# The tail of a two-layer residual kernel: finish steps for two blocks at once, a subtraction moved to GpSimd, and another order of work on TensorE and ScalarE

**Profile.** How to read it: one execution, slowest core, us unless ns; L and a number is a source line. 1 busy time by engine, 2 the same in 40 slices (tenths; PEclk the granted TensorE clock), 3 DMA queues, 4 the chain that set the end, 5 groups by cost and what they waited for, 6 DMA issues and landing times.

```text
span 1139.2 us, 14893 instructions
## 1 busy us (share of the span) xinstructions
PE 1125.6 (99%) x4955; PEld 922.1 (81%) x4955; DVE 800.9 (70%) x1186; ACT 651.2 (57%) x1170; POOL 266.2 (23%) x363
## 2 busy tenths in 40 slices
PE   8999999999999999999999999999999999999997
PEld 5788888888888888888888888888888888877775
DVE  6967767667676776666766677767677687657756
ACT  6756655555555555555555555555555566545663
POOL 7511612133241202120212111111112143202100
PEclk9999999999999999999999999999999999999999
DMA  5100100001000000000000000000000011000002
GB/s 160 56 28 28 47 23 15 29 28 28 29 28 28 28 28 28 29 28 29 28 28 29 28 28 29 23 16 19 28 28 29 28 56 56 28 1 28 1 1 75
DMA packets 38637, 36.70 MB, mean 32 GB/s; under 512 B 3232, under 2 KB 38560, under 8 KB 38560
## 3 DMA queue, kind: packets, MB, share of 16 engines
q1 hardware_dynamic: 37744, 35.21, 9.6%
q10 hardware_dynamic: 816, 0.52, 0.1%
HBM read 33.63 MB, written 2.10 MB: 31 GB/s over the span
## 4 chain that ended last, share of the span: by engine, by line
PE 94%; DVE 2%; issue 0%; ACT 0%; DVEq 0%; ACTq 0%
PE acc L1115 11%; PE acc L1117 11%; PE acc L1116 11%; PE v_ps L1115 8%; PE v_ps L1117 8%; PE v_ps L1116 8%; PE e_ps L1117 6%; PE e_ps L1116 6%; PE e_ps L1115 6%; PE g_ps L1117 5%; PE g_ps L1115 5%; PE g_ps L1116 5%; DVE x_nat L1025 1%; PE e_ps L1190 0%; PE g_ps L1237 0%
## 5 line engine op out<-in xcount | busy, mean ns | idle before, releaser
L1115 PE MATMUL acc<-h_hi,wd_hi 128*128 128x512 f32 x576 | 225.4, 391 | 0.0
L1117 PE MATMUL acc<-h_lo,wd_hi 128*128 128x512 f32 x576 | 224.2, 389 | 0.0
L1116 PE MATMUL acc<-h_hi,wd_lo 128*128 128x512 f32 x576 | 224.1, 389 | 0.0
L622 ACT ACTIVATE silu<-g_ps 128x512 f32<-128x512 f32 x144 | 86.2, 598 | 224.8 <-PE g_ps L1117 224.8
L616 ACT ACTIVATE v_ps<-g_ps 128x512 f32<-128x512 f32 x144 | 83.9, 583 | 188.5 <-PE g_ps L1117 188.4
L880 DVE TENSOR_TENSOR gate<-e_ps,v_part 128x512 f32<-128x512 f32 x144 | 99.4, 691 | 119.8 <-PE e_ps L1117 119.0
L898 DVE SCALAR_TENSOR_TENSOR v_ps<-silu,gates,v_ps 128x512 f32<-128x512 f32 x144 | 108.7, 755 | 93.2 <-PE v_ps L1117 91.9
L1115 PE MATMUL v_ps<-xs_hi,wq_hi 128*128 128x512 f32 x432 | 168.5, 390 | 2.3 <-DVE up L885 1.7
L1117 PE MATMUL v_ps<-xs_lo,wq_hi 128*128 128x512 f32 x432 | 168.1, 389 | 0.0
L1116 PE MATMUL v_ps<-xs_hi,wq_lo 128*128 128x512 f32 x432 | 168.1, 389 | 0.0
L468 POOL TENSOR_TENSOR wd_hi<-raw_d,zero 128x256 fp32r<-128x256 f32 x80 | 54.7, 683 | 424.4 <-PE acc L1117 422.3
(11 more groups left out here) (187 smaller groups left out, 1906.8 us busy)
## 6 DMA issues: line engine op xcount, KB each, us to landing
raw_d<-in_L_cond_Wd SPq DMA_DIRECT2D x35, 256.0 KB, 3.6
raw<-in_L_cond_Wg SPq DMA_DIRECT2D x34, 256.0 KB, 2.6
raw<-in_L_cond_Wu SPq DMA_DIRECT2D x34, 256.0 KB, 3.1
out_x<-x_nat SPq DMA_DIRECT2D x8, 256.0 KB, 2.1
x_nat<-in_x SPq DMA_DIRECT2D x7, 256.0 KB, 5.5
raw<-in_L_cond_Sg SPq DMA_DIRECT2D x5, 256.0 KB, 2.7
raw<-in_L_cond_Su SPq DMA_DIRECT2D x5, 256.0 KB, 2.9
raw_d<-in_L_cond_Sd SPq DMA_DIRECT2D x5, 256.0 KB, 3.8
```

The source lines that it names most:

```text
L622: nc.scalar.activation(silu0[:, i % 2, :], g_ps[:], ACT.Silu).then_inc(silu0_done, 1)
L1115: nc.tensor.matmul(ps, w_hi, a_hi, start=start, stop=False, skip_group_check=True)
L1116: nc.tensor.matmul(ps, w_lo, a_hi, start=False, stop=False, skip_group_check=True)
L1117: return nc.tensor.matmul(ps, w_hi, a_lo, start=False, stop=stop, skip_group_check=True)
```

**Starting point.**

- median of 3 runs: 1140.45 us (1140.44 to 1140.49)
- profiled execution, its time: 1140.93 us
- its span: 1139.2 us
- PE / PEld busy: 1125.6 / 922.1 us
- DVE / ACT / POOL busy: 800.9 / 651.2 / 266.2 us
- tail, 1115 to 1120 us, busy: PE 4.18, DVE 4.55, ACT 2.78, POOL 0.00 us
- 1120 to 1125: PE 5.00, DVE 3.63, ACT 3.92, POOL 0.00 us
- 1125 to 1130: PE 3.80, DVE 3.70, ACT 1.99, POOL 0.00 us
- 1130 to 1135: PE 4.33, DVE 4.58, ACT 0.00, POOL 0.00 us
- 1135 to 1140: PE 0.00, DVE 1.56 us
- granted TensorE clock: 1.00 in every stretch from 1085 to 1135, 0.72 from 1135 to 1140

**Computes.**

```python
def reference(x, fside, shared_gate, prompt_type, Wg, Wu, Wd, Sg, Su, Sd, W1, b1, v):
    # x: (2, 1024, 256); 8 experts and a shared one, F = 1024; A = 64
    # first layer
    g = jnp.einsum('bsd,edf->ebsf', x, Wg)
    u = jnp.einsum('bsd,edf->ebsf', x, Wu)
    expert_outs = jnp.einsum('ebsf,efd->ebsd', silu(g) * u, Wd)
    expert_output = jnp.einsum('be,ebsd->bsd', fside, expert_outs)
    shared = jnp.einsum('bsf,fd->bsd', silu(x @ Sg) * (x @ Su), Sd)
    x = x + (1.0 - sg) * expert_output + sg * shared
    # second layer
    scores = jnp.einsum('bsa,a->bs', jnp.tanh(jnp.einsum('bsd,da->bsa', x, W1) + b1), v)
    mask = where(pt == 0, l <= j, where(pt == 1, l >= j, l != j))      # per batch
    p = jax.nn.softmax(where(mask, scores[:, None, :], -1e30), axis=-1)
    pooled = jnp.einsum('bjl,bld->bjd', p, x) / mask.sum(-1)[..., None]
    return x + pooled
```

**Modification.**

- The pooled banks are allocated as two pairs (`acc_of[0]`, `v_both`), and `finish` handles two neighbouring blocks: one product by the count and one reciprocal of two columns, then the two 256-column steps.
- `rest_carry` runs on GpSimd for both batches, behind its first-layer work.
- VectorE makes batch 1's arguments for the probabilities before its block weights, and finishes six blocks of batch 0 before `rest_sum(1)`.
- ScalarE: for batch 1 the copies of `x1` start earlier, all eight probability blocks go ahead of the carries, and the second half of the carries comes behind `copy_sum(1)`.
- TensorE: the transposes of batch 1's `x1` come earlier, `pooled` is split into `pool_probs` and `pool_carries`, the first products of batch 0 are placed among the spreads of the maxima, and `block_sums(1)` comes behind the third pair of batch 0 instead of the second.

```diff
--- before.py
+++ after.py
@@ -111,6 +111,9 @@
         def bank(name):
             return ctx.enter_context(nc.psum_tensor(name, [P, BANK], F32))
 
+        def banks(name, n):
+            return ctx.enter_context(nc.psum_tensor(name, [P, n, BANK], F32))
+
         def sem(name):
             return ctx.enter_context(nc.semaphore(name))
 
@@ -234,10 +237,12 @@
             x1.append(place(f"x1_{b}", [P, NJ, XA], F32, at))
             assert at + NJ * XA * 4 <= l1_at[b] + 5 * S * 4 + (NJ * XA * 4 + 511) // 512 * 512 + S * 4
 
-        acc = [[bank(f"acc{d}{t}") for t in range(NT)] for d in range(KD)]
+        acc_of = [banks(f"acc_of{t}", KD) for t in range(NT)]
+        acc = [[acc_of[t][:, d, :] for t in range(NT)] for d in range(KD)]
         g_ps = bank("g_ps")
         e_ps = bank("e_ps")
-        v_ps = [bank(f"v_ps{i}") for i in range(2)]
+        v_both = banks("v_both", 2)
+        v_ps = [v_both[:, i, :] for i in range(2)]
 
         x_loaded = [[sem(f"x_loaded{b}{i}") for i in range(NJ // PIECE)] for b in range(B)]
         gates_loaded = sem("gates_loaded")
@@ -323,19 +328,21 @@
         EDIAG = tuple(f"ediag{at}" for at in LANES)
         MAXIMA = ("neg", "negr", "negl", "neg0", "neg1")
         dve_steps(0, *BLOCKS, *JOINS, *CARRIED, *MAXIMA, "parg0", "parg1", *EDIAG)
-        dve_steps(1, *BLOCKS, *JOINS, *CARRIED, *MAXIMA, *EDIAG, "parg0", "parg1")
-        dve_steps(0, *(f"{n}{j}" for j in range(NJ) for n in ("den", "rden")))
-        dve_steps(1, *(f"{n}{j}" for j in range(NJ) for n in ("den", "rden")))
+        dve_steps(1, *BLOCKS, *JOINS, *CARRIED, *MAXIMA, "parg0", "parg1", *EDIAG)
+        dve_steps(0, *(f"{n}{j}" for j in range(0, NJ, HEAD) for n in ("den", "rden")))
+        dve_steps(1, *(f"{n}{j}" for j in range(0, NJ, HEAD) for n in ("den", "rden")))
 
 
         L1_AT = end_of_b[0] + LAG + 1
-        X1 = [[e_ps, g_ps, g_ps, e_ps], [g_ps, e_ps, g_ps, e_ps]]
+        X1 = [[e_ps, g_ps, g_ps, e_ps], [g_ps, v_ps[1], g_ps, e_ps]]
         COL = e_ps[:, 0:NJ]
         ROW = [ps[:, 0:P] for ps in (g_ps, acc[0][NT - 1])]
         BLK = [ps[:, 0:NJ] for ps in (e_ps, acc[1][NT - 1])]
         MAXB = [[e_ps, e_ps], [acc[d][NT - 1] for d in range(KD)]]
         SUM = [ps[:, 0:XA] for ps in (v_ps[0], g_ps)]
-        POOLED = [v_ps[1], *(acc[d][0] for d in range(KD)), v_ps[0]]
+
+        POOLED_PAIR = [acc_of[0], v_both]
+        POOLED = [acc[0][0], acc[1][0], *v_ps]
 
         def weights(n):
             hi, lo = (wq_hi, wq_lo) if n % RING < RING // 2 else (wq_hi2, wq_lo2)
@@ -564,10 +571,26 @@
                 split_d(n)
             assert steps[0] == CONST_STEPS
 
+            def rest_carry(b, n):
+
+                half, rows = slice(n * BANK, (n + 1) * BANK), slice(LANES[2], LANES[2] + LANE)
+                pool.wait_ge(carry_rounded, b * NT + n + 1)
+                nc.gpsimd.tensor_tensor(carry_r[b][rows, half], carry[b][rows, half],
+                                        carry_r[b][rows, half].bitcast(F32), ALU.subtract).then_inc(carry_done, 1)
+
             for b in range(B):
                 pool.wait_ge(p_done[3], end_of_b[b] + 1)
                 nc.gpsimd.memset(x1[b][:, :, D:XA], 1.0).then_inc(x1_ones, 1)
                 nc.gpsimd.memset(e_diag[b][:], 0.0).then_inc(diag_zeroed, 1)
+
+            pool.wait_ge(d_split, NU)
+            pool.wait_ge(x1_ones, B)
+            pool.wait_ge(diag_zeroed, B)
+            for b in range(B):
+                for n in range(NT):
+                    if b * NT + n:
+                        pool.wait_ge(carry_done, b * NT + n)
+                    rest_carry(b, n)
 
         @block.scalar
         def _(act):
@@ -783,19 +806,21 @@
                 round_carry(0, n)
             exp_probs(0, range(NJ))
             tanh(1)
+            copy_x1(1, 0)
             copy_col(1)
             copy_row(1)
+            copy_x1(1, 1)
+            exp_blocks(1)
             copy_sum(0)
-            copy_x1(1, 0, 1)
-            exp_blocks(1)
             copy_x1(1, 2, 3)
-            for n in range(NT):
-                blocks = range(n * BANK // P, (n + 1) * BANK // P)
+            halves = [range(n * BANK // P, (n + 1) * BANK // P) for n in range(NT)]
+            for blocks in halves:
                 exp_probs(1, blocks)
-                if n:
-                    copy_sum(1)
-                exp_carry(1, blocks)
-                round_carry(1, n)
+            exp_carry(1, halves[0])
+            round_carry(1, 0)
+            copy_sum(1)
+            exp_carry(1, halves[1])
+            round_carry(1, 1)
 
         @block.vector
         def _(dve):
@@ -999,13 +1024,6 @@
                         e_diag[b][:, :, at:at + NJ], e_blk[:, b, :].unsqueeze(2).broadcast_to([P, NJ, NJ]), eye[:],
                         ALU.mult))
 
-            def rest_carry(b, n):
-
-                half, rows = slice(n * BANK, (n + 1) * BANK), slice(LANES[2], LANES[2] + LANE)
-                dve.wait_ge(carry_rounded, b * NT + n + 1)
-                nc.vector.tensor_tensor(carry_r[b][rows, half], carry[b][rows, half],
-                                        carry_r[b][rows, half].bitcast(F32), ALU.subtract).then_inc(carry_done, 1)
-
             def rest_sum(b):
 
                 rows = slice(LANES[1], LANES[1] + LANE)
@@ -1014,17 +1032,20 @@
                                         ALU.subtract).then_inc(sum_copied, 1)
 
             def finish(b, blocks):
-                for j in blocks:
-                    ps = POOLED[j % len(POOLED)]
-                    dve.wait_ge(pool_done, b * NJ + j + 1)
-                    step_done(f"den{j}", b, nc.vector.tensor_tensor(den[:, b, j:j + 1], ps[:, D:D + 1],
-                                                                    cnt[:, b, j:j + 1], ALU.mult))
+
+                for j in blocks[::HEAD]:
+                    n, two = b * NJ + j, slice(j, j + HEAD)
+                    pair = POOLED_PAIR[n // HEAD % len(POOLED_PAIR)]
+                    dve.wait_ge(pool_done, n + HEAD)
+                    step_done(f"den{j}", b, nc.vector.tensor_tensor(den[:, b, two], pair[:, :, D], cnt[:, b, two],
+                                                                    ALU.mult))
                     after_step(f"den{j}", b)
-                    step_done(f"rden{j}", b, nc.vector.reciprocal(rden[:, b, j:j + 1], den[:, b, j:j + 1]))
+                    step_done(f"rden{j}", b, nc.vector.reciprocal(rden[:, b, two], den[:, b, two]))
                     after_step(f"rden{j}", b)
-                    nc.vector.scalar_tensor_tensor(out=x_nat[:, b, j, :], in0=ps[:, 0:D],
-                                                   scalar=rden[:, b, j:j + 1], in1=x1[b][:, j, 0:D],
-                                                   op0=ALU.mult, op1=ALU.add).then_inc(out_done, 1)
+                    for i in range(HEAD):
+                        nc.vector.scalar_tensor_tensor(out=x_nat[:, b, j + i, :], in0=pair[:, i, 0:D],
+                                                       scalar=rden[:, b, j + i:j + i + 1], in1=x1[b][:, j + i, 0:D],
+                                                       op0=ALU.mult, op1=ALU.add).then_inc(out_done, 1)
 
             def second_layer(k):
 
@@ -1072,8 +1093,6 @@
             block_weights(0)
             add_acc(0, NG - 1)
             add_acc(1, NG - 1)
-            for n in range(NT):
-                rest_carry(0, n)
             block_maxima(1)
             max_joins(1)
             carried_maxima(1)
@@ -1081,16 +1100,12 @@
             for n in range(NT):
                 spread_out(1, n)
             rest_sum(0)
-            block_weights(1)
             for n in range(NT):
                 prob_args(1, n)
-            half = len(POOLED)
-            finish(0, range(half))
-            rest_carry(1, 0)
-            finish(0, range(half, half + HEAD))
+            block_weights(1)
+            finish(0, range(6))
             rest_sum(1)
-            rest_carry(1, 1)
-            finish(0, range(half + HEAD, NJ))
+            finish(0, range(6, NJ))
             finish(1, range(NJ))
 
         @block.tensor
@@ -1220,8 +1235,12 @@
 
             def transpose_x1(b, *banks):
                 for n in banks:
-                    if n >= 2:
-                        pe.wait_ge(x1_copied, b * NB + n - 1)
+                    if b == 0 and n >= 2:
+                        pe.wait_ge(x1_copied, n - 1)
+                    elif n == 2:
+                        pe.wait_ge(x1_copied, NB + 1)
+                    elif n == 3:
+                        pe.wait_ge(col_ready, B)
                     for j in range(JB):
                         for k in range(KD):
                             tok = (n * JB + j) * P
@@ -1239,21 +1258,28 @@
                 if NJ - 1 in blocks:
                     mm.then_inc(sum_done, 1)
 
-            def pooled(b, blocks):
+            def pool_probs(b, blocks):
                 for j in blocks:
                     n = b * NJ + j
-                    if n >= len(POOLED):
```

(47 more changed lines are left out.)

**Forecast.** The prediction took VectorE's work behind its wait for TensorE as the bound: going on at about 1126.8, five pairs in 6.3 us end near 1133.1 instead of 1136.69, a gain of 3.5 us, giving 1137.0 us, range 1136.1 to 1138.3.

**After the run.**

| | before | after |
|---|---|---|
| median | 1140.53 us (1140.44 to 1142.68, 6 runs) | 1137.5 us (1136.29 to 1138.39, 6 runs) |
| profiled execution: time, span | 1140.93, 1139.2 us | 1136.29, 1134.6 us |

The account below looks back on a forecast made before the run.

Parts of the forecast that it names:

- Where the end is set: Behind the first layer's last product: VectorE sets the end, going on at about 1126.8 us after batch 1's block sums.
- The price of a pair: Finishing blocks on VectorE: an estimated 1.26 us a pair in place of 1.56, paying the 0.30 once for two blocks.
- the 0.1 us that it allowed for GpSimd: Batch 1's second carry, arriving around 1129.5, about when pair three wants it: 0.1 us of delay allowed.
- its gain of 3.5 us: End of VectorE's last pair: near 1133.1 instead of 1136.69 us, five pairs taking 6.3 us behind 1126.8.
- The carries' rest: Its 0.68 us leaves VectorE; GpSimd takes an estimated 1.5 us for 512 columns, from 0.74 measured for 256.
- Six blocks finished ahead of the block sums: VectorE can finish six blocks of batch 0, not four, before batch 1's block sums stall it; named as a benefit.
- The sum of the prediction: Block sums from about 1122.1, 0.6 later, to near 1125.6; VectorE on at 1126.8; five pairs, 6.3 us, to 1133.1.
- The clock: TensorE's longer waits halve its clock behind 1123: 2.2 us a pair, about 1141.5 us; chance of slower by over 0.2%: 0.03.

**Why the prediction was right, and where it was wrong.**

**The main cause.** The tail is what follows the first layer, counted from the first matmul of batch 1's attention projection to the last finished block. In it VectorE waits for TensorE's block sums of batch 1, and from then on works almost without a gap to the last block. Taking work from VectorE behind that wait is most of what made the kernel faster. Finishing two blocks at once, put alone into the kernel before, shortened the tail from 30.42 to 28.23 us, 2.19 us. The new orders of work alone, with blocks finished singly and the carries' rest (`rest_carry`) on VectorE, shortened it by 0.92 us; orders and pairs together by 3.07 us (to 27.35), nearly the sum of the two. The carries' rest on GpSimd brought the last 0.84 us, to 26.51. Together that is 3.91 us; the measured ratio of the times, 0.9966 (0.9956 to 0.9976), is 2.7 to 5.0 us.

**Where the end is set: right.** The prediction put it on VectorE behind its wait, and placed the moments well: counted from the tail's start, by the chain of waits it had the block sums begin at 15.83 us (measured 15.88), and VectorE go on at 20.53 (measured 20.52). The changed kernel goes on there at 1126.08 and ends at 1132.07, five pairs at 1.18 us and nothing between them. TensorE's pair of products (0.87 us) and carries (0.25 us) was shorter than VectorE's pair, so it kept up.

**The price of a pair: right in kind, 0.08 us too high.** The prediction said 1.26 us; it is 1.18 (the steps by the count began at 1126.08, 1127.27, 1128.45, 1129.62 and 1130.80). It added two 256-column steps at the 0.48 us that one shows, but the second of them, or the next step by the count, starts 0.40 us after such a step does. The kernel before has it too: behind the 256-column step at 1135.43 comes

```profile
1135.83 0.15 DVE L1020 TENSOR_TENSOR den<-v_ps,cnt 128x1 f32<-128x1 f32 x1
```

So a block cost 0.78 us as 0.40 and 0.38, and a pair saves the whole 0.38, not 0.30. The five pairs took 5.99 us to the last end where the prediction had 6.3; with the 0.1 us that it allowed for GpSimd, this makes up the 0.4 between its gain of 3.5 us and the 3.91 of the tail.

A step by the count costs the same for two columns as for one, 0.15 to 0.16 us, which is why the pair pays. The Trainium skill, VectorE: DVE Perf Modes, section "The TRN2 errata", gives (N + 151) cycles at 0.96 GHz for an fp32 `tensor_tensor` addition of N columns, measured there at 512 and 2048; carried down to one column or two it makes an estimated 0.16 us for both. The traces agree, and so does the 512-column subtraction of the carries' rest, 0.68 us here and 0.69 by the formula.

**The carries' rest: right in kind, its price too high.** This is the low part of the carries (`rest_carry`), made in two halves per batch. The prediction took an estimated 1.5 us on GpSimd for each half and allowed 0.1 us of delay. GpSimd took 1.27 us and was done with the last half at 1128.46, before the carries of batch 1's third pair began on TensorE at 1128.98, so nothing was lost, and the pair that VectorE finished beside it took the same 1.18 us as the next one. With only the carries' rest put back on VectorE, the half of batch 1 that lies behind the wait cost time: the tail grew by 0.84 us. From one pair's step by the count to the next it was 2.02 us (1126.40 to 1128.42) instead of 1.19: the step's own 0.68 us, the gaps around it, and 0.1 us because it started only when the 256-column step before it had ended, not 0.40 us after its start. The other half fell into the wait and cost nothing.

By the Trainium skill, GPSIMD Engine Reference, section 3.1, an fp32 `tensor_tensor` addition of 2048 columns takes 1.96 times as long on GpSimd as on VectorE. Here, for a subtraction of 512 columns, it is 1.27 to 0.68 us, 1.87 times, and it was still worth moving, because GpSimd had nothing else to do.

**Six blocks finished ahead of the block sums: wrong.** The prediction named it as something that the change gives that VectorE can finish six blocks of batch 0, not four, before batch 1's block sums stall it. It takes from the gain. VectorE's third pair only fills a wait, and that pair's work on TensorE, ahead of the block sums, makes the wait end later; TensorE even stands idle for 0.42 us until VectorE has freed the banks for it. With the block sums put back behind the second pair, and all else as changed, they began 13.93 us into the tail instead of 15.72, VectorE waited 2.00 us instead of 2.62, and the tail was 25.89 us instead of 26.51. So this part of the new orders costs 0.62 us, while all of them together still gained 0.92. The ranges of the two kernels' times overlap, so the 0.62 rests on one trace each. The sum of the prediction did carry the later start of the block sums, which is why its time still came out close.

What the other orders bring can be read from two traces in which the block sums stand behind the same two pairs: with only the finishing in pairs put into the kernel before, they began 14.99 us into the tail (1121.12 - 1106.13); with all of the change but their own later place, at 13.93. That is 1.06 us earlier; besides, the rest of the sum (0.42 us on VectorE) now lies ahead of VectorE's wait instead of behind it. In the kernel before, eight transposes begin on TensorE at 1118.09, right ahead of the first products of batch 0 at 1119.02; in the changed one the last transposes begin at 1115.14 and the first products at 1116.02. No run took these orders apart.

**The clock: the fall did not come.** The prediction's way to a slower kernel was that TensorE's clock drops to half behind 1123 us, while it waits in the tail. Busy time by stretch in the changed kernel (PE, PEld, DVE, ACT, POOL), and behind it the granted clock, the DMA share and GB/s:

```profile
1120.00:1125.00 5.00, 4.93 (x24) 4.29 (x25) 2.62 (x10) 2.23 (x8) 1.26 (x1) 1.00 0.46 156
1125.00:1130.00 5.00, 5.00 (x27) 4.31 (x26) 4.07 (x15) 2.01 (x6) 1.27 (x1) 1.00 0.27 97
1130.00:1133.00 3.00, 0.75 (x5) 0.48 (x3) 1.99 (x6) 0.00 (x0) 0.00 (x0) 1.00 0.56 198
1133.00:1134.00 1.00, 0.00 (x0) 0.00 (x0) 0.00 (x0) 0.00 (x0) 0.00 (x0) 1.00 0.73 257
1134.00:1135.00 1.00, 0.00 (x0) 0.00 (x0) 0.00 (x0) 0.00 (x0) 0.00 (x0) 0.79 0.00 0
```

It is 1.00, the level of 2.4 GHz, until 1134, and falls only behind TensorE's last matmul, which ended at 1130.75. TensorE hardly waited either: it was busy for 9.93 of the 10 us from 1120 to 1130.

**Tail and median.** The tail became 3.91 us shorter, 0.4 more than forecast, and the medians differ by only 3.03 us, 0.4 less than forecast. The difference between the two goes with the mean granted clock of the executions. At 1.000 the changed kernel took 1136.29 us and the kernel before, in later executions, 1140.06 to 1140.93; at 0.999 it is 1136.51 and 1136.95 against 1140.32 to 1141.15, at 0.998 1138.05 to 1138.39 against 1141.57 to 1142.81. By the medians that is 4.0, 4.2 and 4.0 us, near the 3.91 us of the tail. Three of the six executions behind the changed kernel's median were at 0.998, while five of the six of the kernel before lay at 1140.44 to 1140.58. So the median of 1137.5 us came out 0.5 above the predicted 1137.0, where the tail by itself would have put it about 0.4 below.

**What stays open.** Why some executions are granted a lower clock, and where in them it lies: the traces are of executions at 0.999 and 1.000, with 1.00 in every stretch of the tail in which TensorE works. What brings the 0.7 us ahead of the tail between the two profiled executions is open as well.

**What to carry to other kernels.**

When an engine waits once and then works without a gap to the end, split its work at that wait: what lies behind is paid in full, what lies ahead only fills the wait, as long as it is shorter than the wait. Small per-block steps of a column or two cost their fixed time, so do them for several blocks at once, and give independent steps behind the wait to an idle engine even if it takes nearly twice as long. On the engine that is waited for, put the work that ends the wait first as soon as its inputs are there, ahead of work that merely keeps the waiting engine busy.

**What the runs showed that was not expected.**

The gains of the parts added up almost exactly: 2.19 us for the pairs and 0.92 for the orders against 3.07 for both. And a 256-column step with PSUM and SBUF inputs lets the next instruction start after 0.40 us although it is itself shown with 0.48, whether the next one is the second of the pair or the step by the count, which has a semaphore ahead of it; sums made of such durations come out too long. Not every next instruction does so: the carries' rest started 0.51 us after such a step (1122.96 to 1123.47 in the kernel before). And executions that differ by 0.002 in their mean granted clock differ by 1.7 to 2.1 us in time, as much as the largest of the parts compared here; so kernels are best compared by executions at the same one.
